# Inverse norms of queries and keys by an integer guess and three Newton steps on VectorE

### What is the reference?

```python
h = shift_token(x)
q, k, v = split_heads(h @ wqkv)              # 8 heads of width 64
q = q / clip(norm(q, axis=-1), 1e-12) * qs   # norm = sqrt(sum of squares)
k = k / clip(norm(k, axis=-1), 1e-12) * ksc
q, k = rotary_xpos(q, k)
o = local_attention(q, k, v)                 # scores (with q * 8), softmax, values
x = x + merge_heads(o) @ wo
x = x + gated_gelu_ffn(layernorm(shift_token(x)))
```

### What does the change do?

ScalarE's square root, its tile and its semaphore go away. VectorE instead waits for the sums of squares themselves, makes a first guess of the inverse root from the number's bits (a shift to the right by one, and the constant minus the result), and then makes three Newton steps. Before there was one Newton step behind the reciprocal of the square root.

```diff
+I32 = mybir.dt.int32
+SEED = 0x5F3759DF
...
-        root = sb("root", [P, 2, TB, H])
...
-                def roots(j, kind):
-                    act.wait_ge(norms_ready, j * 2 + kind + 1)
-                    act.activation(root[:, kind, :, :], norms[:, kind, :, :], ACT.Sqrt).then_inc(rooted, 1)
...
-                    if ja is not None and slot in (5, 9):
-                        roots(ja, slot // 9)
...
                     if j >= 1:
                         dve.wait_ge(scaled, (j - 1) * NQK + kind * TB + TB)
-                    dve.wait_ge(rooted, j * 2 + kind + 1)
-                    c(dve.reciprocal(guess[:, kind, :, :], root[:, kind, :, :]))
-                    c.wait()
-                    c(dve.tensor_tensor(corr[:, kind, :, :], guess[:, kind, :, :], guess[:, kind, :, :], ALU.mult))
-                    c.wait()
-                    c(dve.tensor_tensor(corr[:, kind, :, :], corr[:, kind, :, :], norms[:, kind, :, :], ALU.mult))
-                    c.wait()
-                    c(dve.tensor_scalar(corr[:, kind, :, :], corr[:, kind, :, :], -0.5 * scale, 1.5 * scale,
-                                        ALU.mult, ALU.add))
-                    c.wait()
-                    dve.tensor_tensor(inv_norm[:, kind, :, :], corr[:, kind, :, :], guess[:, kind, :, :],
-                                      ALU.mult).then_inc(inv_ready, 1)
+                    dve.wait_ge(norms_ready, j * 2 + kind + 1)
+                    g, n, e = guess[:, kind, :, :], norms[:, kind, :, :], corr[:, kind, :, :]
+                    c(dve.tensor_scalar(g.bitcast(I32), n.bitcast(I32), 1, None, ALU.logical_shift_right))
+                    c.wait()
+                    c(dve.tensor_scalar(g.bitcast(I32), g.bitcast(I32), -1, SEED, ALU.mult, ALU.add))
+                    c.wait()
+                    for step in range(3):
+                        by = scale if step == 2 else 1.0
+                        c(dve.tensor_tensor(e, g, g, ALU.mult))
+                        c.wait()
+                        c(dve.tensor_tensor(e, e, n, ALU.mult))
+                        c.wait()
+                        c(dve.tensor_scalar(e, e, -0.5 * by, 1.5 * by, ALU.mult, ALU.add))
+                        c.wait()
+                        if step < 2:
+                            c(dve.tensor_tensor(g, e, g, ALU.mult))
+                            c.wait()
+                    dve.tensor_tensor(inv_norm[:, kind, :, :], e, g, ALU.mult).then_inc(inv_ready, 1)
```

More of the change, by code:

```diff
@@ L1712, in layer0_ffn @@
         psR = ctx.enter_context(nc.psum_tensor("L0f_psR", [P, RING, S], F32))
-        (laid, tables, vec, ring_full, ht_ready, squared, squares_used, rotated, added_swapped, norms_ready, rooted,
+        (laid, tables, vec, ring_full, ht_ready, squared, squares_used, rotated, added_swapped, norms_ready,
          inv_ready, scaled, qkt_ready, v_ready, over_loaded, scores_done, lowered, probs_ready, probs_turned, pt_ready,
@@ L1716, in layer0_ffn @@
          gated_ready, out_added, added) = (sem(n) for n in (
-             "laid tables vec ring_full ht_ready squared squares_used rotated added_swapped norms_ready rooted "
+             "laid tables vec ring_full ht_ready squared squares_used rotated added_swapped norms_ready "
              "inv_ready scaled qkt_ready v_ready over_loaded scores_done lowered probs_ready probs_turned pt_ready "
```

### What does the profiler show before the change?

The page is one execution under the profiler, slowest core; times in us unless marked ns, Lnnn a source line. Parts: engine busy times, 40 slices in busy tenths (PEclk is TensorE's granted clock), DMA queues, the critical chain, the costliest instruction groups (busy, mean ns, idle before and its releaser), DMA issues. The chain is left out here.

```text
span 2135.1 us, 33818 instructions
## 1 busy us (share of the span) xinstructions
PE 1676.2 (79%) x11417; PEld 1134.2 (53%) x11417; DVE 1145.8 (54%) x3289; ACT 891.1 (42%) x1779; POOL 286.6 (13%) x482
## 2 busy tenths in 40 slices
PE   4987986788778887769999999799996224885278
PEld 1554543455555554546666666577774112662257
DVE  4766765766666556424455555322323886335653
ACT  1755754444554545325556565333332111331111
POOL 1211212422332223000000000000000001001130
PEclk9999998798999989989999999899998555885579
DMA  4000001100000000020000000000002000002010
GB/s 149 2 1 3 2 2 70 36 19 1 19 18 19 7 13 19 1 89 31 1 0 0 0 0 0 0 1 0 0 0 118 0 0 1 1 0 60 30 30 21
DMA packets 13004, 40.63 MB, mean 19 GB/s; under 512 B 2726, under 2 KB 8144, under 8 KB 10832
## 3 DMA queue, kind: packets, MB, share of 16 engines
q1 hardware_dynamic: 12112, 37.45, 5.5%
q0 software_dynamic: 768, 1.57, 0.3%
HBM read 28.94 MB, written 2.62 MB: 15 GB/s over the span
## 5 line engine op out<-in xcount | busy, mean ns | idle before, releaser
L654 ACT ACTIVATE L1f_hT<-L1f_psH,w_L1f_b 128x512 f32<-128x512 f32 x132 | 89.4, 687 | 125.2 <-PE L1f_psH L691 125.2
L1222 DVE TENSOR_REDUCE L0a_neg_max<-L0a_psA 128x1 f32<-128x512 f32 (+3 forms) x264 | 116.2, 482 | 40.8 <-PE L0a_psA L1048 40.3
L1969 PE MATMUL L0f_psR<-arena,L0f_hT 128*128 128x512 f32 x192 | 107.8, 659 | 23.5 <-DVE L0f_part L2049 14.8
L700 PEld LDWEIGHTS L1f_psY<-arena,L1f_hT 128*128 128x128 f32 x1024 | 119.1, 192 | 13.5 <-issue 13.4
L804 DVE SCALAR_TENSOR_TENSOR X<-L1f_psY,L1f_gates,X 128x128 f32 x128 | 36.0, 344 | 164.7 <-PE L1f_psY L700 164.7
L700 PE MATMUL L1f_psY<-arena,L1f_hT 128*128 128x128 f32 x1024 | 119.5, 275 | 0.0
L1781 POOL TENSOR_TENSOR L0f_qk<-L0f_qk,L0f_part 128x512 f32<-128x512 f32 x64 | 81.2, 1268 | 259.2 <-DVE L0f_part L2049 259.2
L989 ACT ACTIVATE arena<-L0a_psB 128x512 f32<-128x512 f32 (+1 forms) x192 | 94.0, 524 | 49.2 <-PE L0a_psB L1074 49.2
L691 PE MATMUL L1f_psH<-L1f_xT,arena 128*128 128x512 f32 x224 | 106.7, 621 | 2.4 <-DVE L1f_xT L788 2.4
L1403 ACT ACTIVATE L1a_probs<-L1a_psS,L1a_neg_max 128x512 f32<-128x512 f32 (+3 forms) x128 | 67.2, 528 | 67.1 <-DVE L1a_neg_max L1604 67.1
L1564 DVE SCALAR_TENSOR_TENSOR L1a_look<-L1a_th_look,const_f 128x512 f32<-128x512 f32 x34 | 23.5, 692 | 124.5 <-ACT L1a_th_look L1394 124.5
(11 more groups left out here) (503 smaller groups left out, 4114.1 us busy)
## 6 DMA issues: line engine op xcount, KB each, us to landing
arena<-in_L3f_gate_up SPq DMA_DIRECT2D x4, 1536.0 KB, 11.5
L0f_v_over<-L0f_v SPq DMA_DIRECT2D x8, 520.0 KB, 5.7
arena<-in_L1f_W SPq DMA_DIRECT2D x2, 2048.0 KB
L0f_v_over<-L0f_v SPq DMA_DIRECT2D x8, 390.0 KB, 3.7
arena<-in_L1a_qkv SPq DMA_DIRECT2D x1, 3072.0 KB, 10.1
arena<-in_L3f_down SPq DMA_DIRECT2D x4, 768.0 KB, 10.9
arena<-in_L0f_wqkv SPq DMA_DIRECT2D x1, 1536.0 KB, 6.3
arena<-in_L2f_qkv SPq DMA_DIRECT2D x1, 1536.0 KB, 13.5
```

Of the source, the lines that this page charges most:

```text
L654: act.activation(hT[:, e % 2, f, :], psH[:, f, :], ACT.Relu, bias=w["b1"][:, e % E * FC + f:e % E * FC + f + 1]).then_inc(h_ready, 1)
L700: last = pe.matmul(psY[:, e % 2, t * P:(t + 1) * P], hT[:, e % 2, f, t * P:(t + 1) * P], w["W2"][:, e, f, :], start=f == 0, stop=f == FC - 1)
L1222: last = dve.tensor_reduce(neg_max[:, n % 2, i:i + 1], psA[:, m % 2, at:at + (i + 1) * P], AX, ALU.max, negate=True)
L1969: last = pe.matmul(ps, hT[:, t * P:(t + 1) * P], w["wqkv"][:, l, "qkv".index(kind), :], start=True, stop=True)
```

### How fast was the old version?

| what | value |
|---|---|
| time before, median of 3 runs | 2132.44 us (2129.91 to 2137.73) |
| the profiled execution's own time | 2137.05 us |
| its span in the trace | 2135.1 us |
| TensorE busy (matmul) | 1676.2 us, 79% |
| VectorE busy | 1145.8 us, 54% |
| ScalarE busy | 891.1 us, 42% |
| GpSimd busy | 286.6 us, 13% |
| first and last square root of the changed part start at | 374.2 us, 835.9 us |

### What was expected?

The prediction took VectorE as the pacer around the inverse norms in local attention. It added 2.3 us per job, 18 us over eight jobs, cut to 8 us, to 2132 us: 2140 us, range 2116 to 2160 us.

### Did it help?

New time over old: 1.0179, so slower.

| | time, median | range | executions |
|---|---|---|---|
| before | 2134.59 us | 2129.91 to 2137.73 us | 4 |
| after | 2170.82 us | 2170.00 to 2177.81 us | 4 |

The change made the kernel slower: the ratio is 1.0179, with a 95% interval of 1.0149 to 1.0209, or some 38 us. (The ratio is formed from all executions; the two medians alone differ by 36 us.) The forecast was 2140 us, in a range of 2116 to 2160 us. The side was right and the size was not. The profiled execution of the kernel after, 2177.81 us, is the slowest of its four, so its trace shows somewhat more loss than the ratio.

What follows compares the result with a forecast made beforehand.

Steps and rivals of the forecast that it cites:

- Fourteen operations for five, 1.9 us more at each inverse and 30 us in all: VectorE at each inverse: fourteen small operations, 3.2 us, against a reciprocal and four, 1.3 us; 30 us over 16 inverses.
- In the keys' inverse the loads hide and nearly all of 1.9 us is on the path: Keys' inverse: ScalarE waits for VectorE's scores anyway, so VectorE's extra 1.9 us is on the path, less perhaps 0.5 us.
- In the queries' inverse 1.05 us of the exponential's load comes back, and 0.9 us is left: Queries' inverse: load ends 1.05 us after lowered scores; removing it leaves 0.9 us of VectorE's extra 1.9 us.
- Waits for TensorE later in the job take back about half of 18 us: Local attention block: waits for TensorE later in each job absorb about half of 2.3 us per job, 18 us over eight.
- The strongest way to the other side: Table loads delay TensorE in most slots, VectorE's waits absorb its 30 us; half of 37 us returns, giving 2114 us.

### Why was the prediction right about the side and wrong about the size?

**The main cause.** VectorE has nine more small operations in each of the 16 inverses (an inverse turns the sums of squares of a job's keys, or of its queries, into inverse norms). They lengthen it from 1.23 to 3.08 us, at a place where GpSimd's scaling and then TensorE's transposes wait for it. Nine more operations put into the inverse, with the square roots kept, made the kernel 47 us slower (ratio 1.0220); the same nine, put where VectorE waits for the attention output, 4 us (ratio 1.0019, interval 0.9993 to 1.0046). The change itself cost 38 us (ratio 1.0179). Its trace loses 29.4 us in the stretch of the local attention block that holds 15 of the inverses, and TensorE's wait for scaled tiles grows from 23.3 to 50.7 us. That the place decides is shown by the two kernels. That the delay goes by GpSimd, and not by the VectorE work that follows the inverse in program order, is read from the waits alone: TensorE's wait for ScalarE's part of the softmax fell, from 30.4 to 23.7 us.

**Fourteen operations for five, 1.9 us more at each inverse and 30 us in all.** This was right. The trace shows 1.85 us.

**In the keys' inverse the loads hide and nearly all of 1.9 us is on the path.** This was right in kind. The prediction took 1.4 us for each, 11 us for eight jobs, before it halved the sum. With the keys' inverse alone changed the kernel took 18 us more, 10.6 us of it in the stretch with the inverses (1.5 us for each of seven) and most of the rest in the stretch behind them.

**In the queries' inverse 1.05 us of the exponential's load comes back, and 0.9 us is left.** The rows were read rightly, but the term was too small: with the queries' inverse alone changed the kernel took 19 us more, 12.3 us of it in the stretch with the inverses, 1.5 us for each of eight. The 1.05 us does not come back beside a long VectorE chain. With the load kept and the chain made longer, the load ended 1.00 us before the scores that the exponential waits for. And with all 30 loads removed and VectorE's chain kept about as short as before (one Newton step), the kernel took the same time, ratio 0.9995, between 5.5 us faster and 3.6 us slower. In its one trace the stretch with the inverses was 10.4 us shorter, but that did not last to the end. So 38.5 us of ScalarE's time was worth next to nothing over the whole kernel.

The Trainium skill ("ScalarE: Activation LUTs", section "What ACT_TABLE_LOAD costs") gives a switch of table sets 1283 ns for the load and about 1380 ns of drain, 2.66 us together. The trace agrees on the load, 1283 ns, and shows no drain beside it here: an activation ended at 678.53 us, the load ran from 678.54 to 679.82 us, and the square root began at 679.84 us. By the page's figure the removed loads would be an estimated 80 us of ScalarE; by the trace they are 38.5 us, and the measurement decides.

**Waits for TensorE later in the job take back about half of 18 us.** This is the step that failed most. The traces show nothing taken back. In one job in the middle of the block, from one keys' inverse to the next, the kernel before needs 67.26 us and the kernel after 70.27 us, 3.0 us more, where the prediction had 2.3 us before it halved them. These two rows are the starts of the next keys' inverse, before and after; the ones ahead of them began at 613.75 and 632.64 us:

```profile
681.01 0.34 DVE L2064 RECIPROCAL L0f_guess<-L0f_root 128x32 f32<-128x32 f32 x1
```

```profile
702.91 0.17 DVE L2060 TENSOR_SCALAR L0f_guess<-L0f_norms 128x32 int32<-128x32 int32 x1
```

The waits of VectorE for the attention output look like slack (138.9 us before), but they are waits in a ring: TensorE, which they wait for, itself waits for VectorE's earlier work. They did not shrink when VectorE got more to do inside the inverse (145.1 us after). They shrank, to 114.5 us, only when the operations were put inside those waits. In the prediction's own terms: without the halving its sum is 18 us; if the 1.05 us at each of the eight queries' inverses is not counted as a gain either, it is 27 us; and the measured loss is 38 us.

**A term that the sum did not have: TensorE's clock.** In the stretch with the inverses the granted clock went from 0.92 to 0.87, with TensorE waiting more, and the same 3098 matmuls took 18.2 us longer. That belongs to the late inverses: with nine operations more in the inverse and the square roots kept they took 20.8 us longer, and with the nine placed in VectorE's waits 0.5 us. How the 29.4 us of this stretch divide between the wait and the slower matmuls, no run shows. The stretch behind the last inverse, with the same work, took 63.2 us at a granted clock of 0.68, against 53.2 us at 0.90. In the traces of the changed kernel and of the six variants it took 57.7 to 64.7 us, and the longer it took the lower was the clock, 0.79 to 0.66. All these values are mixtures of the two levels, 1.2 and 2.4 GHz. How much of the 10.0 us behind the last inverse is owed to the change stays open: with the added operations placed in the waits, and no inverse lengthened, this stretch also ran at 0.72 and took 61.2 us. The kernel before itself moves: of its 32 executions beside the experiments, the 12 with a mean clock of 0.890 or more have a median of 2132.4 us, and the 11 with 0.884 or less one of 2144.7 us. So some 12 us come and go together with the clock and with no change to the program, and the changed kernel is always on the low side: 0.869 to 0.876 in its four executions. What sets the clock down behind the last inverse was not isolated.

**The strongest way to the other side**, that ScalarE's loads hold up TensorE in most slots and half of 37 us comes back, is excluded. With the loads removed and VectorE's chain about as short as before, at most 5.5 us came back. (Its 2114 us also lay below the low end of the stated range, 2116 us.)

### What carries over to other kernels?

Before work moves from an engine with room to one with room, look at what waits for the result, not at busy shares: here VectorE was busy 54% and had 139 us of waits, and still 1.85 us at one place cost 2.4 us each time (38 us over 16), while 34 us of the same work elsewhere cost almost nothing. In this kernel a wait in a ring of engines that take turns was no slack for work put ahead of it, and work put inside it was nearly free. The 30 table loads, 38.5 us of ScalarE, were worth next to nothing when removed. A load that ends before its activation's input arrives holds up nothing (at the keys' inverse ScalarE waited 1.30 us more behind it); so find for each load whether the next activation starts when the load ends or when its input arrives.

### What did the runs show of the hardware?

Small VectorE operations took up to five times as long while GpSimd was at work. In the kernel with nine operations added in VectorE's waits, most groups of nine took 1.99 us, but in each of five jobs the group behind the queries' inverse took 4.21 us, and single operations took up to 969 ns where the median is 192 ns. The timeline of VectorE and GpSimd in one of these:

```profile
636.57 4.21 DVE L2134 TENSOR_TENSOR L0f_spare<-L0f_guess 128x32 f32<-128x32 f32 x9
640.81 0.18 DVE L2092 RECIPROCAL L0f_inv<-L0f_psO 128x4 f32<-128x4 f32 x1
...
635.33 4.04 POOL L1789 TENSOR_TENSOR L0f_qk<-L0f_qk,L0f_inv_norm 128x512 f32<-128x512 f32 x4 [2.46 <-DVE L0f_inv_norm L2074]
```

GpSimd's four scalings run to 639.37 us, 1.0 us each, and the slow group begins under them. The Trainium skill ("SBUF — State Buffer", section "SBUF: two separate sides") says that VectorE operations with two SBUF inputs and GpSimd operations that read SBUF contend for one shared pair of ports, held by one of them for a whole instruction. The durations agree with that: an operation of 0.19 us that waits out a scaling of 1.0 us would take about 1 us, and the longest took 0.97 us. The inverse's own operations stand ahead of the scalings that they release, and took 0.19 us.

The first use of the shift in the kernel after took 1.26 us, where the other 15 took 0.17 us; once per kernel, that weighs nothing here.
